# Last attention stage: masked values on GpSimd, keys one round sooner, two places for the softmax sums

### What is the reference?

```python
def proj(x, W, bias):
    y = x @ W.T + bias
    y = y.reshape(b, s, H, dk, M)
    return jnp.transpose(y, (0, 2, 1, 3, 4))
qh, kh, vh = (interfere(qh), interfere(kh), interfere(vh))
scores = jnp.einsum('bhqdm,bhkdm->bhqkm', qh, kh) / math.sqrt(dk)
weights = jax.nn.softmax(scores, axis=3)      # over the keys, for each state
out = jnp.einsum('bhqkm,bhkdm->bhqdm', weights, vh)
out = jnp.transpose(out, (0, 2, 1, 3, 4)).reshape(b, s, dm)
return out @ Wo.T + bo
```

### What does the change do?

GpSimd writes the masked values, as four `tensor_scalar` instructions in place of four activations, after its own multiplications of unit 0 and of each odd unit up to 13. The keys are made one round sooner: ScalarE expands half a key group in each even round up to 10, and TensorE makes the matmuls for it in the odd round before and in that round. The sums and their inverses have two places, by the parity of the unit, so that the sum of unit j waits for GpSimd to be done with unit j - 2 and not j - 1.

```diff
@@ tensor
             pe.wait_ge(*vx_done(2 * T + u // 2 + 1))
+            pe.wait_ge(*zero_set(2))
@@
-            if T + 1 < DC:
-                if u % 2 == 0:
-                    n = 2 * (T + 1) + u // 2
+            n = (j + 5) // 2
+            if n < 2 * DC:
+                if j == 0:
+                    pe.wait_ge(*q_out(8))
+                    k_rows(1, 0, 7, range(DC))
+                elif j % 2:
                     pe.wait_ge(*k_out(n))
-                    if n == 2:
-                        pe.wait_ge(*q_out(8))
-                k_rows(T + 1, u // 2, 7, range(2 * (u % 2), 2 * (u % 2) + 2))
+                    k_rows(n // 2, n % 2, 7, range(2))
+                else:
+                    k_rows(n // 2, n % 2, 7, range(2, DC))
@@ vector, total(j)
-            pr, tot = f(PR[j], 2048, 32, S), f(W0 + 800, 32)
+            pr, tot = f(PR[j], 2048, 32, S), f(W0 + 800 + j % 2 * 32, 32)
             v.wait_ge(*exp_done(j + 1))
-            if j:
-                v.wait_ge(*att_done(2 * j))
+            if j >= 2:
+                v.wait_ge(*att_done(2 * j - 2))
@@ scalar
-        def values(T, h):
-            act.wait_ge(*vd_in(64 * (T + 1)))
-            if T:
-                act.wait_ge(*o_mm(UN * (T - 1) + 2 * h + 2))
-            else:
-                act.wait_ge(*zero_set(2))
-            for k in range(M3):
-                s = act.activation(vx[:, 8 * h:8 * h + 8, k // 2, :, k, :].rearrange("p b h d -> p b h d"),
-                                   f(VD + h * 1024, 1024).rearrange("p (b h m d) -> p b h m d", b=8, h=4, m=M3)[:, :, :, k, :],
-                                   ACT.Copy, scale=m.const("m_half")[:, 2 * (k % 2):2 * (k % 2) + 1])
-            s.then_inc(vx_done.sem, 1)
@@
-            if u == 0:
-                values(T, 0)
-            if u == 2:
-                values(T, 1)
             if j:
                 turned(j - 1)
-            if T + 1 < DC and u % 2:
-                keys(T + 1, u // 2)
+            if j % 2 == 0 and j // 2 + 2 < 2 * DC:
+                keys((j // 2 + 2) // 2, j // 2 % 2)
@@ pool
+        def values(T, h):
+            g.wait_ge(*vd_in(64 * (T + 1)))
+            if T:
+                g.wait_ge(*o_mm(UN * (T - 1) + 2 * h + 2))
+            for k in range(M3):
+                s = g.tensor_scalar(vx[:, 8 * h:8 * h + 8, k // 2, :, k, :].rearrange("p b h d -> p b h d"),
+                                    f(VD + h * 1024, 1024).rearrange("p (b h m d) -> p b h m d", b=8, h=4, m=M3)[:, :, :, k, :],
+                                    m.const("m_half")[:, 2 * (k % 2):2 * (k % 2) + 1], None, ALU.mult)
+            s.then_inc(vx_done.sem, 1)
@@ pool, for each unit j
-                pr, tot = f(PR[j] + h * 1024, 1024, 16, S), f(W0 + 800 + 16 * h, 16)
+                pr, tot = f(PR[j] + h * 1024, 1024, 16, S), f(W0 + 800 + j % 2 * 32 + 16 * h, 16)
                 g.tensor_tensor(pr, pr, tot.unsqueeze(2).broadcast_to([P, 16, S]), ALU.mult).then_inc(att_done.sem, 1)
+            if j == 0:
+                values(0, 0)
+            elif j % 2 and (j + 1) // 2 < 2 * DC:
+                n = (j + 1) // 2
+                values(n // 2, n % 2)
```

More of the change, by code:

```diff
@@ L1864, in tensor @@
         for j in range(NU):
-            T, u = j // UN, j % UN
             if j + 2 < NU:
```

### Where does the old version spend its time?

The page is one execution under the profiler, slowest core; times in us unless marked ns, Lnnn a source line. Parts: engine busy times, 40 slices in busy tenths (PEclk is TensorE's granted clock), DMA queues, the critical chain, the costliest instruction groups (busy, mean ns, idle before and its releaser), DMA issues.

```text
span 1805.0 us, 21297 instructions
## 1 busy us (share of the span) xinstructions
PE 1638.7 (91%) x8900; PEld 1182.1 (65%) x8900; DVE 1024.2 (57%) x1328; ACT 501.1 (28%) x744; POOL 579.4 (32%) x370
## 2 busy tenths in 40 slices
PE   8899989998799889989999998999799877779998
PEld 2264358886388677767777777778655445548886
DVE  6987852224715645555455645545551488476666
ACT  4130020103422124323232333322112377630000
POOL 4817732220544223223131313311040144562221
PEclk9989999999999979989999999999989999889999
DMA  2000041002000310101011010100301011400000
GB/s 119 1 1 1 1 164 47 24 1 123 12 1 1 117 35 24 36 24 59 0 59 35 25 36 24 36 1 1 142 0 24 0 36 38 179 1 7 13 13 18
DMA packets 18016, 66.49 MB, mean 37 GB/s; under 512 B 1440, under 2 KB 9760, under 8 KB 13312
## 3 DMA queue, kind: packets, MB, share of 16 engines
q1 hardware_dynamic: 17920, 65.12, 10.4%
HBM read 58.82 MB, written 2.10 MB: 34 GB/s over the span
## 4 chain that ended last, share of the span: by engine, by line
PE 69%; DVE 15%; POOL 7%; ACT 5%; issue 3%; DMA 1%; SPq 0%; DVEq 0%; ACTq 0%; POOLq 0%
PE banks L270 42%; PE banks L264 21%; POOL arena L1545 3%; PE banks L399 2%; DVE arena L1387 2%; DVE arena L442 1%; PE banks L1835 1%; POOL grouped_split L1564 1%; DVE arena L234 1%; POOL w_lo L2298 1%; ACT arena L1479 1%; ACT arena L1478 1%; PE banks L2097 1%; ACT dense L1943 1%; POOL arena L1550 1%
## 5 line engine op out<-in xcount | busy, mean ns | idle before, releaser
L270 PE MATMUL banks<-grouped_split 128*128 128x512 f32 x1536 | 394.2, 411 | 16.0 <-DVE grouped_split L1415 9.9
L270 PEld LDWEIGHTS banks<-grouped_split 128*128 128x128 f32 x1536 | 293.8, 196 | 84.0 <-DVE grouped_split L1415 9.4
L1545 POOL TENSOR_TENSOR arena<-arena,grouped 128x512 f32<-128x512 f32 x80 | 105.3, 1321 | 386.4 <-ACT arena L1479 386.3
L270 PE MATMUL banks<-experts_split 128*128 128x512 f32 (+1 forms) x792 | 180.0, 389 | 1.9 <-DVE experts_split L627 1.9
L270 PEld LDWEIGHTS banks<-experts_split 128*128 128x128 f32 (+1 forms) x792 | 146.1, 185 | 35.1 <-DVE experts_split L624 2.1
L1383 DVE TENSOR_TENSOR arena<-banks,grouped 128x512 f32<-128x512 f32 x80 | 54.6, 682 | 171.9 <-ACT arena L1479 171.9
L264 PE MATMUL banks<-arena 128*128 128x64 f32 (+2 forms) x730 | 129.6, 332 | 8.3 <-DMA arena<-in_c 6.4
L264 PEld LDWEIGHTS banks<-arena 128*128 128x128 f32 x730 | 116.7, 215 | 31.0 <-issue 18.6
L1387 DVE TENSOR_TENSOR arena<-arena 128x512 f32<-128x512 f32 x80 | 89.4, 1118 | 63.8 <-POOL arena L1545 62.8
L655 DVE SCALAR_TENSOR_TENSOR arena<-banks,experts,arena 128x512 f32<-128x512 f32 x64 | 47.8, 750 | 111.3 <-PE banks L270 111.2
L264 PE MATMUL banks<-dense 128*32 128x64 f32 (+4 forms) x1738 | 88.7, 307 | 23.2 <-ACT dense L1943 9.2
(11 more groups left out here) (288 smaller groups left out, 3005.6 us busy)
## 6 DMA issues: line engine op xcount, KB each, us to landing
grouped<-in_attn SPq DMA_DIRECT2D x16, 1024.0 KB, 5.0
experts<-in_expert SPq DMA_DIRECT2D x8, 1024.0 KB, 4.9
linear<-in_ffn SPq DMA_DIRECT2D x1, 4096.0 KB, 15.0
grouped<-in_attn SPq DMA_DIRECT2D x8, 512.0 KB, 3.6
dense<-arena SPq DMA_DIRECT2D x16, 256.0 KB, 4.9
dense<-in_w SPq DMA_DIRECT2D x1, 3584.0 KB, 12.1
dense<-in_attn SPq DMA_DIRECT2D x1, 3072.0 KB, 12.7
dense<-in_w SPq DMA_DIRECT2D x1, 2688.0 KB, 10.2
```

Source lines behind the costliest of these rows:

```text
L270: s = pe.matmul(dst, lhsT=lhsT[i], rhs=rhs[j], start=(k == 0 and x == 0), stop=(k == n - 1 and x == 2))
L1545: g_.tensor_tensor(rot, rot, f(SIN + h * HALF, HALF), ALU.mult).then_inc(rot_sin.sem, 1)
```

### How fast was the old version?

| what | before |
|---|---|
| time, median of 3 (range) | 1810.57 us (1807.59 to 1816.55) |
| profiled execution: its time, its span | 1806.27 us, 1805.0 us |
| mean granted TensorE clock | 0.955 |
| busy in 1475 to 1508 us (four units): PE, VectorE, ScalarE, GpSimd | 24.30, 27.79, 25.15, 15.04 us |
| granted clock in 1440 to 1475, 1475 to 1508, 1508 to 1541, 1541 to 1575 us | 0.90, 0.95, 0.93, 0.87 |
| start of the subtraction L1906 of unit 3, of unit 15 | 1445.96, 1545.74 us |
| last `times_v` of the stage begins | 1564.93 us |

### What was expected?

VectorE, at 7.2 us a unit, was taken to bound the attention's steady rounds once its wait went. Gains of 11 us there and 3 us at the end made 14 us, giving 1796.5 us, range 1789 to 1805 us.

### Did it help?

Change in run time: -0.5%.

The changed kernel takes 1800.72 us (median of 7, 1797.92 to 1805.89) against 1809.96 us (median of 7) for the kernel before on the same chips: a ratio of 0.995, 95% interval 0.993 to 0.997, 9.2 us less. The profiled executions have spans of 1796.7 and 1805.0 us. The last attention is 8.1 us shorter in that of the changed kernel; it began 1.8 us sooner there, and what follows it took 1.5 us longer.

A forecast was written before the change was run, and what follows sets the result against it.

The forecast's parts named there:

- VectorE's 7.2 us a unit is the floor, and the wait of 1.93 us before the subtraction is what stands above it: Attention's steady rounds: two units need VectorE 14.3 us but take 16.3; the missing 2 us is one wait for TensorE's turning.
- The values on ScalarE, 2.05 us, are that wait: Steady rounds: the turning waits for ScalarE's copies, behind four value activations of 0.51 us; the change removes these 2.05 us.
- Keys one round sooner take the expansion away from the scores that need it, and the wait vanishes where the clock is full: Steady rounds: sooner keys free the scores of the expansion; at full clock the wait vanishes and rounds fall to 7.2 us.
- The first rounds gain about nothing, as the first keys stand ahead of the second exponential: Start of the attention: about no gain, since the first keys now stand ahead of the second exponential.
- Twelve rounds gain 11 us, with 3 us already given back to the lower clock: Unit 3 to unit 15: 99.8 us falls to 86 at 7.2 us a round; 3 us given back for lower-clock stretches.
- the 86 forecast: Unit 3 to unit 15: twelve rounds at VectorE's 7.2 us take 86 us, before 3 us is given back.
- The second place for the sums gives 3 us at the end: End of the attention: the last sum's 3.9 us wait for GpSimd goes; 3 us counted, as GpSimd is next in line.
- GpSimd has room: Every second round: four new instructions at 0.5 to 0.8 us, 2 to 3.2 us, fit beside 7.6 us in 14.3 us.
- The gain in the stage reaches the end: After the attention: the next stage's load starts no later relative to the stage's end, so 14 us should reach the program's end.
- The forecast of 14 us: Whole attention stage: a gain of 11 us in the twelve rounds and 3 us at the end, about nothing at the start.

### Why the direction was right and the gain too large

The kernel took 1800.7 us where 1796.5 had been forecast: 9 us gained and not 14. The main cause of the gain is that ScalarE no longer writes the masked values, 1.6 us in every second round, between an exponential and the copies that let TensorE go on turning weights. Moved alone to GpSimd, they take 12.95 us off the stage (140.95 us against 153.90) and give 0.9885 of the time before (0.983 to 0.9941); put back on ScalarE, with the other two parts kept, they bring the time back to that of before (ratio 1.000). Some 2.3 us of the 12.95 go with the clock, which was 1.00 from unit 3 to unit 15 in that execution and 0.91 before; at 2.4 GHz two rounds fell from 16.3 to 14.7 us, which is 9.4 us over the twelve. The main cause of the missing gain is the other half of the change, the keys made one round sooner: with them back in their old rounds the kernel took 1792.8 us, and the stage 139.0 us against 145.8. Of these 6.8 us, 4.4 lie in the first rounds, where the chain that causes them is seen; 2.5 go with stretches at 1.2 GHz, whose cause stays open.

Point by point:

- *VectorE's 7.2 us a unit is the floor, and the wait of 1.93 us before the subtraction is what stands above it.* Right. With three of the four key copies left out from the second head group on every round from unit 3 to unit 15 took 7.05 us, VectorE's own time, and the clock stayed at 1.00.
- *The values on ScalarE, 2.05 us, are that wait.* Right as to the cause, shown by the values moved alone and by the values put back, and too large. The four activations overlap and hold ScalarE for 1.6 us (from 1467.47 to 1469.06 us in the kernel before). With them alone on GpSimd the wait in every second round fell from 1.93 to 0.36 us, and unit 3 to unit 15 from 99.8 to 88.1 us.
- *Keys one round sooner take the expansion away from the scores that need it, and the wait vanishes where the clock is full.* This step failed: 0.67 us of the wait stayed at full clock, and 1.35 us in the rounds behind a slow stretch. TensorE's wait for the keys did go, but VectorE had hardly been waiting there: its maximum started 0.16 us late in four such rounds of the kernel before, and 0.82 us in one behind a slow stretch. What the expansion does hold up is the next exponential, and behind it the copies and the turning, and it does so in any round in which it stands. At full clock a key round took 7.68 us with sooner keys and 7.67 us with old ones; nothing was there to gain. The prediction put no price on the expansion in its new place. The key copies begin only when TensorE has turned four groups and made the key matmuls, and last 2.78 us; in both orders they stand behind the copies of the turned weights and ahead of the next exponential. Where the turning was 0.19 us late, the copies began 1.66 us and not 0.96 us after the subtraction's start, and the round took 8.37 us.
- *The first rounds gain about nothing, as the first keys stand ahead of the second exponential.* The mechanism was named, the price was not taken: it is a loss. Keys, exponential, copies and turning follow each other, and the subtraction of unit 3 waited 3.84 us for them, 0.85 us of it because eight transposes ran at 1.2 GHz (1.94 us, and 1.09 with the keys back). From the stage's first maximum to that subtraction it took 34.95 us against 33.77 before, and 30.59 with the keys back. This is 4.4 of the 6.8 us that the sooner keys cost.
- *Twelve rounds gain 11 us, with 3 us already given back to the lower clock.* 7.0 us were measured. At a clock of 1.00 and with old keys the twelve rounds took 88.05 us and not the 86 forecast, as every second one stayed at 7.68 us; the other 4.8 us up to 92.8, where 3 had been allowed, go with the lower clock. With the keys back it was 9.5 us at a granted clock of 0.96, with the values alone moved 11.7 us at 1.00, and in all three runs with sooner keys and values on GpSimd (the whole change; with one place for the sums; with fewer value copies) 6.9 to 7.0 us at 0.92. So the middle loses 2.5 to 4.8 us with the sooner keys, and it goes with stretches at 1.2 GHz: the four key matmuls at 1476.50 us took 3.48 us where they take 1.88. In front of these four TensorE had stood idle for 1.86 us and turned one group, but it stood idle for 2.42 us before 1491.83 us, and the four key matmuls behind that took 1.88 us. Whether the sooner keys cause those stretches or only fall in with them was not settled. The two executions at 1.00 (the values alone moved, most key copies left out) differed from the other six already ahead of the stage: sixteen matmuls there took 7.13 us in them and 8.83 in the others.
- *The second place for the sums gives 3 us at the end.* Wrong in size and place. The last sum's wait did vanish, but with one place only the stage ended just 0.6 us later, as TensorE's and ScalarE's chain for unit 14 was the longer one; the shortening of the last part by 2.3 us is mostly the values', which stood in it too (with them back it was 20.35 us, exactly as before, in spite of two places). That these 2.3 us lie near the forecast 3 is luck. With the keys in their old rounds the second place gave 3.2 us before unit 3 and 1.0 us at the end; the sooner keys hide the first of these. Over the whole stage it was 1.9 us, as the middle was 2.3 us longer at a clock of 0.96 against 1.00.
- *GpSimd has room.* Right from the second head group on, the part that was tried, though its new instructions cost more than estimated: 0.92 us each, and not 0.5 to 0.8. With three quarters of them left out after the first head group, unit 3 to unit 15 took 92.86 us against 92.82. The Trainium skill, GPSIMD Engine Reference, section 4.1 (Engine selection), calls one-input work on GpSimd "roughly line-rate". The rows here do not show that for 256 elements in strided runs of 8: 0.92 us, where the two-input multiplication of 1024 elements takes 1.90 us. No run tells a fixed cost from the cost of an element, and none has VectorE do the same copy.
- *The gain in the stage reaches the end.* Right: 8.1 us in the stage, 8.3 us in the span of the profiled executions, 9.2 us in the medians. The stages ahead and behind differed by 1.8 and 1.5 us, which nearly cancelled.

The forecast of 14 us is nearly what the kernel gains with the keys left where they were: 14.9 us in the stage, ratio 0.9927 (0.9907 to 0.9947). Even there it is not the forecast sum: the first rounds gave 3.2 us, the middle 9.5 and the end 2.2, where 0, 11 and 3 had been counted.

### What carries over to other kernels?

An engine that works in order and serves a loop through two banks can set the pace by everything that stands between two of its services: take work out of that gap, and don't put other work in it to get it done early. Before moving work one round sooner, ask who waits for it now and whether that waiter is on the path; here TensorE waited 1.84 us for the keys and VectorE mostly 0.16 us, so there was nothing to win and 4.4 us to lose in the first rounds. When a change has several parts, cost each by the wait it removes and the wait it makes: in the stage the move of the values gave 13 us, the sooner keys took 7, and the second place for the sums gave 0.7 us beside the sooner keys and 1.9 without them. Before a clock is put down to a kernel, look at the stage ahead of the change, where the code is the same: if the clock differs there too, one profiled execution does not settle it.

### What did the runs show of the hardware?

- The same masked copy of 256 elements, in strided runs of 8, takes ScalarE 0.51 us and GpSimd 0.92 us. GpSimd ran it beside VectorE without either slowing: the subtraction from PSUM took 2.291 us before and 2.292 after, the sum over SBUF 2.276 and 2.270 us, GpSimd's multiplication 1.902 us both times. The Trainium skill, SBUF — State Buffer, section "Who interferes with whom", puts contention between the two engines on VectorE instructions in a two-port mode or with two SBUF inputs; VectorE's maximum, subtraction and sum have at most one SBUF input, and the trace agrees.
- Shorter rounds did not bring a lower clock here. It was 0.91 in the middle of the kernel before, with TensorE busy 74% of the time, and 1.00 in the two kernels with the shortest middle, busy 77% and 81%. These two executions had also been at 2.4 GHz throughout the sixteen matmuls ahead of the stage (7.13 us), where the other six were not (8.83 us). What decides when it falls was not found.
- A program's earlier stages moved by up to 12 us between profiled executions of kernels that are the same up to there (the stage's first maximum at 1409.54 to 1421.33 us); lengths from the stage's first maximum to the subtraction of unit 15 came back within 0.05 us in three kernels that share the key order, the values on GpSimd and the 8.83 us ahead of the stage.
